# Making the masked dA products of the state-space mixer on VectorE instead of GpSimd

**Profiler page.** One profiled execution on the slowest core, in us unless ns is written; L12 is line 12 of the kernel. 1 busy time (PEld: TensorE's weight loads), 2 busy tenths in 40 slices (PEclk: granted clock), 3 DMA queues, 4 the chain that ended last, 5 costly groups with the idle time before them and its releaser, 6 DMA issues.

```text
span 735.6 us, 9947 instructions
## 1 busy us (share of the span) xinstructions
PE 711.7 (97%) x3024; PEld 478.3 (65%) x3024; DVE 444.0 (60%) x1177; ACT 456.1 (62%) x833; POOL 267.6 (36%) x460
## 2 busy tenths in 40 slices
PE   6999999998999999989999999899999999999997
PEld 5566656775676667656766676567666756676664
DVE  3354576568476766674865766567667575673433
ACT  5556676667656765776577556855775578345642
POOL 4212153426251553263423542544335344331100
PEclk9999999999999999999999999999999999999999
DMA  7433323222233222331422233323122323333343
GB/s 294 136 116 132 107 93 127 69 95 94 78 104 101 79 94 79 115 111 54 130 79 87 87 104 97 115 72 108 64 95 78 109 95 106 105 115 100 128 160 97
DMA packets 41413, 77.37 MB, mean 105 GB/s; under 512 B 5520, under 2 KB 5648, under 8 KB 40976
## 3 DMA queue, kind: packets, MB, share of 16 engines
q1 hardware_dynamic: 41072, 76.44, 31.6%
q10 hardware_dynamic: 288, 0.29, 0.2%
HBM read 72.51 MB, written 4.19 MB: 104 GB/s over the span
## 4 chain that ended last, share of the span: by engine, by line
PE 79%; POOL 9%; DVE 5%; ACT 4%; issue 1%; DMA 1%; SPq 0%; POOLq 0%; DVEq 0%; ACTq 0%
PE acc_ps L389 31%; PE up_ps L376 8%; PE up_ps L375 8%; PE up_ps L377 8%; PE d_ps L511 4%; PE b_ps L357 3%; POOL seg_hi L960 2%; POOL seg_lo L962 2%; PE acc_ps L393 2%; PE b_ps L408 2%; PE a_ps L502 2%; PE a_ps L493 2%; PE d_ps L507 1%; ACT L595 1%; PE c_ps L477 1%
## 5 line engine op out<-in xcount | busy, mean ns | idle before, releaser
L389 PE MATMUL acc_ps<-hidden,w 128*128 128x512 f32 x640 | 326.1, 596 | 0.0
L704 DVE TENSOR_TENSOR hidden<-up_ps,gates 128x512 f32<-128x512 f32 x256 | 173.9, 686 | 195.8 <-ACT up_ps L543 176.7
L543 ACT ACTIVATE up_ps<-up_ps,small 128x512 f32<-128x512 f32 x256 | 166.7, 658 | 180.9 <-PE up_ps L377 180.3
L375 PE MATMUL up_ps<-xn_hi,w_hi 128*128 128x512 f32 x320 | 245.0, 766 | 2.8 <-ACT hidden L543 2.1
L376 PE MATMUL up_ps<-xn_lo,w_hi 128*128 128x512 f32 x320 | 126.5, 395 | 0.0
L389 PEld LDWEIGHTS acc_ps<-hidden,w 128*128 128x128 f32 x640 | 110.8, 191 | 24.0 <-issue 9.2
L377 PE MATMUL up_ps<-xn_hi,w_lo 128*128 128x512 f32 x320 | 126.2, 394 | 0.0
L375 PEld LDWEIGHTS up_ps<-xn_hi,w_hi 128*128 128x128 f32 x320 | 60.5, 189 | 79.1 <-issue 58.0
L376 PEld LDWEIGHTS up_ps<-xn_lo,w_hi 128*128 128x128 f32 x320 | 60.7, 190 | 70.5 <-issue 70.0
L377 PEld LDWEIGHTS up_ps<-xn_hi,w_lo 128*128 128x128 f32 x320 | 60.2, 188 | 14.4
L543 ACT ACTIVATE hidden<-up_ps,small 128x512 f32<-128x512 f32 x64 | 43.1, 687 | 26.5 <-PE up_ps L377 25.8
(11 more groups left out here) (184 smaller groups left out, 1087.5 us busy)
## 6 DMA issues: line engine op xcount, KB each, us to landing
gates<-gate_rows SPq DMA_DIRECT2D x256, 256.0 KB, 3.5
gate_rows<-weights SPq DMA_DIRECT2D x64, 32.0 KB, 1.7
out_x<-x_res SPq DMA_DIRECT2D x8, 256.0 KB, 3.6
x_res<-in_x SPq DMA_DIRECT2D x1, 1536.0 KB, 14.0
w<-in_w SPq DMA_DIRECT2D x1, 1280.0 KB, 10.4
gate_chan<-in_w SPq DMA_DIRECT2D x1, 1024.0 KB, 7.8
x_res<-in_x SPq DMA_DIRECT2D x2, 256.0 KB, 7.2
seg<-in_win SPq DMA_DIRECT2D x1, 386.0 KB, 10.8
```

What stands on the lines that cost most here:

```text
L375: nc.tensor.matmul(o, wh, m.xn_hi[:, r % 2, :], start=True, stop=False)
L389: nc.tensor.matmul(m.acc_ps[:, :], m.w2[:, k * P:(k + 1) * P], m.hidden[:, n % RING, :], start=k == 0, stop=k == BLOCKS - 1).then_inc(s["d ...
L543: nc.scalar.activation(o if is_routed(n) else m.hidden[:, n % RING, :], o, ACT.Silu, bias=m.small[:, C_B1 + block_of(n):C_B1 + block_of(n) ...
L704: nc.vector.tensor_tensor(m.hidden[:, n % RING, :], m.up_ps[n % UP_BANKS][:, :], m.gates[:, g % GATE_RING, :], ALU.mult).then_inc(s["gated ...
```

**Starting point.**

| what | before |
|---|---|
| time, median of 3 runs | 737.17 us (737.14 to 737.51) |
| the profiled execution: time, span | 737.33 us, 735.6 us |
| granted TensorE clock, mean | 0.994 |
| PE busy | 711.7 us (97%) |
| DVE busy | 444.0 us (60%) |
| ACT busy | 456.1 us (62%) |
| POOL busy | 267.6 us (36%) |
| PE waited for ACT r_xn | 8.1 us in 9 waits, longest 3.6 |
| PE waited for POOL cwq | 4.1 us in 5 waits, longest 0.9 |
| chain that ended last, by engine | PE 79%, POOL 9%, DVE 5%, ACT 4% |

**Reference program.**

```python
x = x + 0.5 * ffn(layernorm(x))      # 64 experts, top 8, and 2 shared ones
x = x + mixer(layernorm(x))
x = x + 0.5 * ffn(layernorm(x))
# mixer, per token t and head h (4 heads):
dA = dt * A                           # A = -exp(A_log)
state = state * exp(dA) + dt * B x^T
y = state @ C + D * x
```

**Change tried.** The two products of each chunk are issued by VectorE, in the same slots of the mixer, ahead of the mixer's own `mix` and behind the taps of the convolution in that slot. GpSimd no longer issues them.

```diff
 (vector_program, mixer, behind time_steps)
+        for t in range(TPB):
+            if rel == MT["seg_rhs"][t]:
+                upto = m.upto[:, :].unsqueeze(1).to_broadcast([P, NH, P])
+                dve.wait_ge(*done(s["dA_lo"], b))
+                nc.vector.tensor_tensor(m.seg_hi[:, t, :, :], m.dA_hi[:, t, :].bitcast(F32).unsqueeze(2).to_broadcast(
+                    [P, NH, P]), upto, ALU.mult)
+                nc.vector.tensor_tensor(m.seg_lo[:, t, :, :], m.dA_lo[:, t, :].bitcast(F32).unsqueeze(2).to_broadcast(
+                    [P, NH, P]), upto, ALU.mult).then_inc(s["seg_rhs"], 1)
 (pool_program, mixer)
-        for t in range(TPB):
-            if rel == MT["seg_rhs"][t]:
-                upto = m.upto[:, :].unsqueeze(1).to_broadcast([P, NH, P])
-                pool.wait_ge(*done(s["dA_lo"], b))
-                nc.gpsimd.tensor_tensor(m.seg_hi[:, t, :, :], m.dA_hi[:, t, :].bitcast(F32).unsqueeze(2).to_broadcast(
-                    [P, NH, P]), upto, ALU.mult)
-                nc.gpsimd.tensor_tensor(m.seg_lo[:, t, :, :], m.dA_lo[:, t, :].bitcast(F32).unsqueeze(2).to_broadcast(
-                    [P, NH, P]), upto, ALU.mult).then_inc(s["seg_rhs"], 1)
```

**Effect.** New time over old: 1.0433, so slower.

The changed kernel took 769.06 us (median of 4 runs, 767.67 to 771.36), beside 737.34 us of the kernel before in the same session: a ratio of 1.0433 (95% interval 1.0405 to 1.0462), slower by 31.7 us. The profiled execution took 767.67 us, with a span of 765.9 us and a mean granted TensorE clock of 0.981 (0.994 before).

The account below looks back on a forecast made before the run. TensorE, busy 97% of the span, was taken to bound the kernel, so new waits are lost for good. 12 us (even sequences) plus 8 us (odd) on 737 us gave 757 us, range 747 to 769.

Parts of the forecast that it names:

- Moments in the even sequences: Slot 12, even sequences: four products between taps and router's moments make r_xn about 3 us later, 12 us in all.
- The price of a product: VectorE's 64 new products: about 0.92 us each, as its `mix` product of the same size; 7.4 us per sequence.
- Chunk 0 in the odd sequences: Behind the last tap: chunk 0 ready at 321.0, next `up` about 1.9 us later despite cwq's wait going; 8 us.
- I allow half a us per sequence: Slots 16 and 17: products meet a VectorE without gaps and push later `gated` back; 4 us less or more.
- 12 + 8: The forecast's sum: 12 us from r_xn in even sequences, 8 us from the later `up` in odd ones.
- The strongest rival: Three PSUM banks absorb VectorE's lag, only the freed GpSimd counts, kernel ends at 730 us; chance of faster 0.07.
- The 7 us: The rival's saving: four waits for cwq and four for r_xn on TensorE vanish, some 7 us.

**Why the prediction missed.**

The forecast was 757 us with a range of 747 to 769; the kernel took 769.06 us. The direction was right, and so was the reason that TensorE, busy 97%, gives nothing back. The main cause of the 31.7 us is VectorE's program order: its new products stand ahead of instructions that TensorE was about to wait for (the router's moments and logits), and behind the taps, so that chunk 0 itself comes late. With the same products merely moved behind the router's instructions of their slot, the kernel took 753.35 us, 15.7 us less. With only the products of slot 12 on VectorE it took 763.74 us, part of it because GpSimd's products then ran beside VectorE's and slowed them; with only those of slots 16 and 17 there it took 740.91 us.

- **Moments in the even sequences: right mechanism, too large.** Forecast: four products ahead of the router's moments delay a transpose by about 3 us, 12 us in all. Measured: TensorE's wait for r_xn, which the moments lead to, grew from 0.5 to 2.4 us in each of three even sequences and to 2.8 us in the fourth, 8.0 us in all. The price of a product was taken from `mix`, 0.92 us, but one took 0.69 us. In the kernel before, `mix` took 0.98 to 0.99 us in the 25 of 32 cases where GpSimd multiplied 256 columns beside it and 0.69 us in the seven where GpSimd had only a 128x4 operation there, so its mean held contention that the new products, with GpSimd now free, do not meet.
- **Chunk 0 in the odd sequences: right mechanism, too large.** Forecast: the next `up` comes 1.9 us later, 8 us in all. Measured: 0.5 us later; TensorE waits 1.76 us for the chunk, but 0.48 us for the taps and 0.85 us for cwq go, and four products at a distance of 0.6 us hold `gated` for 2.4 us only. By the waits, this step cost 5.2 us at chunk 0 less 3.4 us at cwq, 1.8 us in all.
- **The step that failed: "I allow half a us per sequence" for what the products of slots 16 and 17 push back.** It looked at `gated` alone, and its 4 us stood in the range only and not in the sum, 12 + 8. What stands behind the products of slot 16 is the router's logits, which empty the PSUM bank of the sums of slot 18. With the backlog of slot 12 they come so late that TensorE waits 2.5 us in each odd sequence, 10.7 us in all with two short waits in even ones. The later products alone do little: with slot 12 left to GpSimd, and so without the backlog, the wait is 0.4 us at most.
- **Missing altogether: the clock.** Behind some of the new waits TensorE's granted clock fell from 1.00 to 0.51, and the same products took longer: its busy time rose by 8.8 us. That the idle wait ahead of the sums matters is shown: with most of it filled with products whose result is thrown away, the stretch behind it ran at 1.00 in all four odd sequences, where the clock had fallen in three of four, and the kernel took 761.6 us, less than without the added work. Which wait is followed by a fall stays open: with that one filled, the clock of the profiled execution fell behind more of the other waits, and its mean was 0.980 against 0.981. The Trainium skill, "TensorE: Matmul & The Clock Gate", section "HAM oscillation — how this bites in real kernels", tells of a kernel whose work after each wait starts at the lower clock; the trace agrees for some of the waits (0.51 behind the one in sequence 3), not for all: in sequence 2 no fall followed a wait of 2.44 us.

Together: 8.0 for r_xn, 10.7 for the sums, 5.2 net for chunk 0, less 3.4 for cwq, and 8.8 for the clock, 29.3 of the 30.3 us by which the span of the profiled execution grew. That the forecast came within 12 us of the measured time is in part luck: the two steps that made up its 20 us measured 8.0 and 1.8 us, and the two that its sum left out measured 10.7 and 8.8 us.

The strongest rival was that three PSUM banks absorb the lag and the freed GpSimd saves 7 us; GpSimd saved 3.4 us at cwq and nothing at r_xn. The 7 us were also read too high: four waits for cwq and four for r_xn come to 5.4 to 6.0 us in the kernel before.

**What to carry to other kernels.**

Before work moves to a less busy engine, list what stands behind it in that engine's queue and, for each, who waits for it and with what slack, down to the instruction that empties a bank; the busy share says nothing about it. Take the price of an operation from a row that ran under the same neighbours: look at the shortest and the longest of a group, not at its mean. And price a wait on a TensorE that is otherwise full at its length plus, behind some of the waits, a stretch at the lower clock: here 8.8 us beside 20.5 us of waits.

**What the runs showed of the hardware.**

Operations of VectorE and GpSimd that ran side by side on SBUF slowed each other. A 128x512 product took 0.68 us on VectorE alone and 1.52 us beside one of GpSimd, which itself went from 1.04 to 1.50 us; and small operations of GpSimd on 4 columns rose from 0.19 to 0.54 us beside VectorE's products. The Trainium skill, "GPSIMD Engine Reference", section "Specifications", says that GpSimd shares its SBUF interfaces with VectorE and that instructions of VectorE with two SBUF inputs contend; the traces agree.

The clock fell behind short waits: behind one of 2.5 us in the changed kernel, and behind one of 1.77 us with the products moved behind the router's, where it was 0.59 over the 4.2 us that followed. It did not fall behind each wait of that length: with the products moved, a wait of 1.77 us was followed by a fall in sequence 3 and by none in sequences 1 and 7.
